# Two graph layers on one core: banks of the projection and context, and VectorE's order in the projection stage

## What was changed

Four things are changed. Group 1 of the projection uses banks 4 to 7 instead of 0 to 3, so project(1) waits for no eviction, project(2) waits for the evictions of group 0, and support(0), which uses banks 4 to 7 too, waits for those of group 1. The context goes to bank 6 or 7 by the parity of the tile, so TensorE waits for the eviction of the tile before the last. In VectorE's projection step the evictions and moments of group k stand ahead of the split of the context of group k+2. At the end the sum of the misses stands ahead of the last two evictions.

```diff
+        def proj_bank(g):
+
+            return 4 if g == 1 else 0
...
-            def context_products(t, m):
+            def context_products(t, b, m):
...
-                        last = pe.matmul(bank(6), pT[m][:, lh * (SC // P) + k, :], VV[:, (SC // P) * m + k, rh, :],
+                        last = pe.matmul(bank(6 + b), pT[m][:, lh * (SC // P) + k, :], VV[:, (SC // P) * m + k, rh, :],
...
                     t = idx(c)
-                    wait_from(pe, context_made, t)
+                    if not isinstance(t, int) or t >= 2:
+                        pe.wait_ge(context_made, t - 1)
...
-                        context_products(t, m)
+                        context_products(t, c[1], m)
...
                 for s in range(GT):
-                    if g:
-                        pe.wait_ge(x1_made, GT * (g - 1) + s + 1)
-                    group_product(0, oT[g % 2], w2p, s, proj_full)
+                    if g >= 2:
+                        pe.wait_ge(x1_made, GT * (0 if g == 2 else g - 1) + s + 1)
+                    group_product(proj_bank(g), oT[g % 2], w2p, s, proj_full)
...
                 for s in range(GT):
-                    if g:
+                    if g == 0:
+                        pe.wait_ge(x1_made, GT + s + 1)
+                    else:
                         pe.wait_ge(support_hi, GT * (g - 1) + s + 1)
                         pe.wait_ge(support_lo, GT * (g - 1) + s + 1)
                     group_product(4, h2T[g % 2], w1p, s, support_full)
...
             project(0)
+            pe.wait_ge(context_made, NT)
             project(1)
             pe.wait_ge(w1_back, 16)
-            pe.wait_ge(context_made, NT)
...
-                    dve.tensor_scalar(o32, bank(6), linv[:, 1:2], None, ALU.mult).then_inc(context_made, 1)
+                    dve.tensor_scalar(o32, bank(6 + c[1]), linv[:, 1:2], None, ALU.mult).then_inc(context_made, 1)
...
-                dve.scalar_tensor_tensor(X[:, s, :], bank(s), col(I_O), X[:, s, :], ALU.mult, ALU.add).then_inc(x1_made, 1)
+                dve.scalar_tensor_tensor(X[:, s, :], bank(proj_bank(g) + s), col(I_O), X[:, s, :], ALU.mult, ALU.add).then_inc(x1_made, 1)
...
             def projection_step(k):
+                if k < NG:
+                    group_moments(k)
                 if k + 2 < NG:
                     lower_context(k + 2)
                 if k < NG:
-                    group_moments(k)
                     normalise2(k)
...
             conv_step(NT // 2 - 1, 1)
-            conv_out(NT // 2 - 1, 0)
-            conv_out(NT // 2 - 1, 1)
-
-
             dve.wait_ge(adj_compared, NT)
             dve.tensor_reduce(miss2[:, 0:1], miss[:], AX_X, ALU.add).then_inc(misses_summed, 1)
+            conv_out(NT // 2 - 1, 0)
             dve.wait_ge(misses_shared, 1)
             dve.tensor_scalar(flag[:], miss2[:, 1:2], 1.0, None, ALU.min).then_inc(flag_made, 1)
+            conv_out(NT // 2 - 1, 1)
```

## The computation

```python
h = relu(layernorm(x))
q = h @ Wq.T + bq;  k = key @ Wk.T + bk;  v = value @ Wv.T + bv
s = (q @ k.T) / 64 * adj
s = where(abs(s) < 1e-5, -1e9, s)
x = x + (softmax(s) @ v) @ Wm.T + bm      # Wv and Wm are multiplied together first
h = relu(layernorm(x))
out = x + adj @ (h @ weight) + bias
```

## Baseline

| | |
|---|---|
| time, median of 3 | 2169.69 us (2168.28 to 2170.07) |
| profiled execution | 2167.19 us, span 2165.4 us, granted clock 0.989 |
| PE busy | 2113.1 us, 98% |
| DVE busy | 1314.9 us, 61% |
| ACT busy | 633.5 us, 29% |

### Profiler output for the unedited kernel

One profiled execution on the slowest core, in us unless ns is written; L12 is line 12 of the kernel. 1 busy time (PEld: TensorE's weight loads), 2 busy tenths in 40 slices (PEclk: granted clock), 3 DMA queues, 4 the chain that ended last, 5 costly groups with the idle time before them and its releaser, 6 DMA issues.

```text
span 2165.4 us, 24672 instructions
## 1 busy us (share of the span) xinstructions
PE 2113.1 (98%) x9736; PEld 970.2 (45%) x9736; DVE 1314.9 (61%) x1588; ACT 633.5 (29%) x784; POOL 147.7 (7%) x107
## 2 busy tenths in 40 slices
PE   8987999999999999999999999999799999999998
PEld 4444444444444444444444444444344444444443
DVE  4877766556556556656655655655478655555553
ACT  4868433322322333332242333233122100000000
POOL 0332000000000000000000000001365000000000
PEclk9998999999999999999999999999999999999999
DMA  6856463453453354354345345335899999999994
GB/s 225 303 215 243 115 162 88 115 147 87 107 148 94 96 133 120 87 123 138 87 112 150 87 106 144 98 93 117 236 283 219 256 255 266 263 263 267 265 267 123
DMA packets 531050, 362.87 MB, mean 168 GB/s; under 512 B 470337, under 2 KB 470337, under 8 KB 522305
## 3 DMA queue, kind: packets, MB, share of 16 engines
q1 hardware_dynamic: 531008, 362.33, 60.7%
HBM read 209.20 MB, written 35.65 MB: 113 GB/s over the span
## 4 chain that ended last, share of the span: by engine, by line
PE 63%; issue 24%; DVE 5%; DMA 3%; ACT 2%; POOL 1%; SPq 1%; POOLq 0%; ACTq 0%; DVEq 0%
PE ps L726 28%; PE ps L706 28%; PE ps L745 5%; POOL work_region L553 1%; PE ps L599 1%; DMA work_region<-in_L_gnn_value_dram 1%; DMA work_region<-work_region 1%; PE ps L606 1%; DVE work_region L1217 1%; DVE key_region L1197 1%; DVE rmax L1219 1%; SPq L443 1%; DMA work_region<-o_scr 1%; DVE value_region L1202 1%; DVE work_region L1252 0%
## 5 line engine op out<-in xcount | busy, mean ns | idle before, releaser
L726 PE MATMUL ps<-key_region,work_region 128*128 128x512 f16 x3072 | 671.5, 380 | 4.3 <-DVE work_region L1252 3.6
L706 PE MATMUL ps<-value_region,work_region 128*128 128x512 f16 x3072 | 670.0, 380 | 2.3 <-DVE work_region L1282 2.3
L726 PEld LDWEIGHTS ps<-key_region,work_region 128*128 128x128 f16 x3072 | 301.0, 98 | 367.7 <-DVE work_region L1252 4.6
L706 PEld LDWEIGHTS ps<-value_region,work_region 128*128 128x128 f16 x3072 | 300.9, 98 | 366.3 <-DVE work_region L1282 2.8
L789 PE MATMUL ps<-key_region,value_region 128*128 128x512 f16 x2048 | 442.2, 379 | 0.0
L956 ACT ACTIVATE work_region<-work_region 128x1024 f32<-128x1024 f32 x128 | 135.2, 1057 | 651.9 <-DVE work_region L1252 647.0
L1223 DVE TENSOR_TENSOR work_region<-work_region 128x1024 f16<-128x1024 f32 x128 | 156.8, 1225 | 254.5 <-ACT work_region L976 254.5
L789 PEld LDWEIGHTS ps<-key_region,value_region 128*128 128x128 bf16 x2048 | 200.4, 98 | 241.6
L1252 DVE SCALAR_TENSOR_TENSOR work_region<-ps,r_s,work_region 128x512 f32<-128x512 f32 x256 | 190.8, 748 | 179.3 <-PE ps L726 178.7
L964 ACT ACTIVATE work_region<-work_region,nbias,sc 128x1024 f32<-128x1024 f32 x128 | 158.5, 1238 | 129.5 <-DVE nbias L1272 128.9
L1217 DVE TENSOR_TENSOR work_region<-work_region 128x1024 f32<-128x1024 f32 x128 | 157.8, 1233 | 4.4
(11 more groups left out here) (124 smaller groups left out, 976.7 us busy)
## 6 DMA issues: line engine op xcount, KB each, us to landing
work_region<-in_adj_dram SPq DMA_DIRECT2D x64, 2048.0 KB, 8.4
work_region<-in_L_gnn_value_dram SPq DMA_DIRECT2D x16, 1024.0 KB, 7.8
work_region<-in_x_dram SPq DMA_DIRECT2D x11, 1024.0 KB, 7.8
value_region<-in_L_gnn_key_dram SPq DMA_DIRECT2D x8, 1024.0 KB, 9.8
q_scr<-work_region SPq DMA_DIRECT2D x8, 1024.0 KB, 5.4
work_region<-q_scr SPq DMA_DIRECT2D x32, 256.0 KB, 8.1
o_scr<-work_region SPq DMA_DIRECT2D x32, 256.0 KB, 8.3
work_region<-o_scr SPq DMA_DIRECT2D x8, 1024.0 KB, 5.9
```

The costliest lines, as they stand in the source:

```text
L706: last = pe.matmul(bank(6), pT[m][:, lh * (SC // P) + k, :], VV[:, (SC // P) * m + k, rh, :], start=(m == 0 and k == 0 and i == 0), stop=( ...
L726: last = pe.matmul(bank(n % 4), qT[s[1]][:, lh, a, :], KT[:, rh, a, n * D:(n + 1) * D], start=(i == 0), stop=(i == 3 * DB - 1))
```

## Forecast, written ahead of the run

TensorE was taken as the bound through the end of project(2), set by group 2's transpose: 7.0 us there, plus 0.2 us or so at the tail. Forecast 2162.5 us, 8 times in 10 between 2158.0 and 2167.0.

## Timing with the edit

About level: a run takes 0.37% less time than it did.

The changed kernel takes 2160.81 us (2159.48 to 2163.0), against 2169.5 us (2167.24 to 2170.07) for the kernel before in the same comparison, six runs each. The ratio is 0.9963, with a 95% interval of 0.995 to 0.9976, so it is faster by 5.2 to 10.8 us. The profiled execution has a span of 2158.5 us, against 2165.4.

What follows compares the result with a forecast made beforehand.

Steps and rivals of the forecast that it cites:

- The start of project(2): Projection stage: project(2) waits for group 2's DMA transpose, landing between 1561 and 1563.8, and starts at about 1562.4 us.
- The term for the stage: Context-to-projection change: project(2) ends at 1575.1 instead of 1582.1 us, a gain of 7.0 us.
- the tail: End of the program: the flag is made earlier, but the last store stays behind the last eviction; 0.2 us or so.
- The step on the turned h2: Ahead of support(0): its turned h2 should be there, since VectorE reaches its split some 5 us earlier.
- the slow start of project(2): Projection stage: after idle time project(2) runs slow, about 12.7 us, and ends at 1575.1 us.
- project(0): Start of the projection: without the 2.27 us wait ahead of the last context tile, it starts at about 1532.4 us.
- From there on the products follow without a pause: TensorE after project(2): products run on without a pause to the end, so project(2)'s end, 7.0 us earlier, counts.
- The way to a slower time: Groups 3 and 4: late transposes idle TensorE repeatedly at a lowered clock, ending at about 2175 us; slower given 0.04.

## Review

### Why the prediction was right, and which of its steps were not

The kernel became faster, from 2169.5 to 2160.81 us (5.2 to 10.8 us by the interval), where 2162.5 us was forecast in a range of 2158.0 to 2167.0. The cause that the runs show: in the old order VectorE's evictions of a projection group stood behind its split of a later context group, which waits for ScalarE and a transfer, and TensorE waited for them ahead of project(1) and project(2). In VectorE's timeline before, the split of group 2 and the evictions of group 0, then the split of group 3 and the evictions of group 1:

```profile
1546.66 2.29 DVE L1231 TENSOR_TENSOR work_region<-work_region 128x2048 f16<-128x2048 f32 x1 [11.00 <-ACT work_region L942]
1548.88 1.40 DVE L1301 SCALAR_TENSOR_TENSOR work_region<-ps,sc,work_region 128x512 f32<-128x512 f32 x2
1566.36 2.28 DVE L1231 TENSOR_TENSOR work_region<-work_region 128x2048 f16<-128x2048 f32 x1
1568.56 1.40 DVE L1301 SCALAR_TENSOR_TENSOR value_region<-ps,sc,value_region 128x512 f32<-128x512 f32 x2
```

VectorE waited 11.00 us at the split while the products of group 0 were made, and project(1) started at 1549.76, behind the first eviction. In the changed kernel the first eviction of group 0 starts at 1533.82. The new order of VectorE, put alone into the kernel before, gives all of the stage's gain: from the start of context tile 30 to the first product of the last stage it takes 221.70 us, the whole change 221.72 us and the kernel before 227.60 us. With the new banks and the old order the stage takes 227.64 us. So the other parts of the change add nothing to the stage, alone or beside the new order. These are single profiled executions; in timed runs the kernel with the order alone gained 5.8 us, the one with the new banks and the old order 1.7 us.

**The start of project(2) was forecast rightly.** The prediction said that the waits for evictions would go, but that project(2) would then wait for the turned context of group 2, whose transpose is issued behind the store of the last context tile; it would start at about 1562.4 and end at 1575.1 us. (This is the third group of the stage, which the prediction calls the second.) It started at 1563.25, when the transpose landed, 9.0 us after its issue, and its successor at 1575.51. With SyncE's wait for that store moved behind the transpose, project(2) started another 3.6 us earlier, so the store and the transpose were the bound. The term for the stage was 7.0 us, and the stage gave 5.88 us; that the total came out nevertheless is in part luck, since the tail gave more than was forecast. The step on the turned h2 held too: VectorE's split of h2 started 5.6 us earlier, at 1558.27 instead of 1563.91, and support(0) did not wait.

**The clock.** The prediction took 12.7 us for the slow start of project(2), from rows in which 48 products after a pause took 12.21 and 12.78 us instead of 10.52; it took 12.42 after a pause of 12.05 us. The granted clock was 1.00 up to the pause, 0.59 in it (1551.2 to 1563.2 us), 0.50 from 1563.2 to 1566.0, 0.83 from 1566.0 to 1569.4 and 1.00 behind that. So TensorE came out of the pause at the lower of its two levels, 1.2 GHz, and went back to 2.4 GHz while it worked. The longer pause cost no more than the shorter ones. The Trainium skill's page TensorE: Matmul & The Clock Gate, in "Wait — 56ns, not 53.3ns?", gives 426.7 ns from the start of one matmul to that of the next at N = 512 at the lower clock and N / 2.4 GHz + about 2.5 ns at the higher. The trace agrees for the higher: 48 products of 512 columns take 10.36 us from start to start, 216 ns each.

**project(0) was forecast 2 us late.** The prediction took only the wait of 2.27 us off its start and had it at 1532.4; it was 1530.31. The last context tile had also run slow behind that wait, 22.58 us instead of 20.88, at a granted clock of 0.92. The miss cost nothing, since the time ran into the wait for the transpose. A second context bank gave the stage nothing with the old order either: with it and the tail as the only changes, the stage took 228.15 us, since project(1) then waited 9.09 us for evictions instead of 4.53.

**"From there on the products follow without a pause" was no fact to build on.** The prediction took it from the trace before, where it held because TensorE came late. With the old order put back and all else of the change kept, project(2) started as early as in the changed kernel, but project(3) waited 4.47 us for the evictions of group 2 and ran 1.7 us slow; the stage took 227.64 us, so nothing was gained. The trace before has the row for it, in VectorE's timeline:

```profile
1587.57 2.29 DVE L1231 TENSOR_TENSOR work_region<-work_region 128x2048 f16<-128x2048 f32 x1 [6.29 <-ACT work_region L942]
1589.78 1.40 DVE L1301 SCALAR_TENSOR_TENSOR value_region<-ps,sc,value_region 128x512 f32<-128x512 f32 x2
```

The first eviction of group 2 was done at about 1590.5 (half of a pair that starts at 1589.78) and project(3) started at 1592.42: 1.9 us of slack, where TensorE was to come 7 us earlier. The forecast total held because the same change also moves these evictions ahead of the split. The prediction did not use that: it spoke only of the waits ahead of project(1) and project(2), so on this step it was lucky. With the new order kept for group 2 and later groups only, and the banks changed, project(3) did not wait and the stage took 223.40 us. So with the new banks 4.2 of the 5.9 us come through group 2 and later ones, and the other 1.7 us through groups 0 and 1, as shorter waits of support(1) (1.9 us in that kernel, 0.25 us in the changed one).

**The way to a slower time was real in kind.** The prediction named late transposes in groups 3 and 4. A transpose of group 3 that lands 12.76 us after its issue is what holds the split, and in the old order the evictions:

```profile
1571.25 12.76 DMA work_region<-work_region
1584.02 0.02 issue
1584.04 0.02 ACTq L948
1584.05 0.04 issue
1584.09 1.91 ACT work_region L949
1586.00 0.02 issue
1586.02 2.29 DVE work_region L1238
```

These pieces are from the chain of waits of the changed kernel. The same split starts 6.9 us behind the first eviction of its step (1579.11) instead of ahead of it, and so delays none of them. Repeated pauses did not come: one wait of 0.25 us is left behind project(2). With project(2) brought forward another 3.6 us, project(3) did wait for this transpose, for 0.51 us.

**The tail was mis-sized.** The prediction gave it 0.2 us, since the last store stays behind the last eviction. From the start of the last eviction to the end of the span, two profiles with the old tail have 6.43 and 6.39 us, and six with the new one 4.82 to 5.85, on average 5.30: about 1.1 us less. Only the order of the sum, the flag and the last two evictions differs there. The step that failed is that the store sets the end. Before, VectorE made the flag, which TensorE, ScalarE, SyncE and VectorE itself wait for at their end, only behind the last eviction:

```profile
2158.97 0.75 DVE L1378 SCALAR_TENSOR_TENSOR work_region<-ps,sc,work_region 128x512 f32<-128x512 f32 x1 [13.06 <-PE ps L789]
2160.39 0.15 DVE L1400 TENSOR_SCALAR flag<-miss 128x1 int32<-128x1 f32 x1 [0.58 <-POOL miss L581]
```

In all eight profiles the last store is issued 0.78 us after the start of the last eviction. In the six with the new tail it takes 2.7 to 3.8 us to land, and the span ends 1.3 to 1.4 us after the landing each time. In the two with the old tail it lands after 2.0 us, but the span ends only some 3.6 us after that, 4.8 to 4.9 us after the flag. So the times point to the flag as what set the end with the old tail, and to the store with the new one.

The two profiled spans differ by 6.9 us, and the stage, the tail and the 0.27 us ahead of the stage account for all of it. The medians differ by 8.7 us. The profiled execution of the kernel before, with 2167.19 us, was 2.3 us faster than the median of its kind, and that of the changed kernel 0.5 us; these 1.8 us lie within the interval and have no cause that a run shows.

### What to carry to other kernels

When a change brings an engine forward by some microseconds, read in the old trace, for the next groups as well, how long before their use each buffer and bank was released; a wait that does not show there may have less slack than the gain. On an engine whose queue is in order, put what another engine needs next ahead of what waits for a transfer. And find the first point that the change does not move (here a transpose behind a store): time won before it, by second banks or removed waits, was worth nothing here.

### What the runs showed of the hardware

Some instructions of VectorE and GpSimd slow each other down when they overlap, and others do not. In VectorE's timeline before, the four normalisations of group 1 (L1330) come after GpSimd's four additions, 1569.44 to 1574.38:

```profile
1575.10 1.91 DVE L1330 TENSOR_SCALAR value_region<-value_region,mv,rs 128x512 f32<-128x512 f32 x4
```

In the changed kernel they overlap:

```profile
1570.21 4.71 DVE L1337 TENSOR_SCALAR value_region<-value_region,mv,rs 128x512 f32<-128x512 f32 x4
```

The normalisations take 4.71 us instead of 1.91, so the change lengthens VectorE's step by 2.8 us. No more than the 0.25 us that support(1) waits can have reached TensorE. GpSimd's four additions take 7.33 us instead of 4.94, but for another reason. The first of them runs beside VectorE's split of the context, which has two inputs in SBUF; GpSimd's timeline from 1566.86 to 1568.0 us and VectorE's:

```profile
1566.86 3.29 POOL L580 TENSOR_TENSOR value_region<-value_region,work_region 128x512 f32<-128x512 f32 x1
```

```profile
1566.75 2.28 DVE L1238 TENSOR_TENSOR work_region<-work_region 128x2048 f16<-128x2048 f32 x1
```

It takes 3.29 us, where one of them took 1.27 us before, and the split is no longer than elsewhere (2.28 us). The other three, beside the normalisations, take 1.3 to 1.5 us each. VectorE's evictions, which read a bank, and its statistics do not take part: before, they run beside the four additions of 4.94 us, and an eviction takes 0.73 us there, as it does elsewhere (0.74 us).

The Trainium skill's page SBUF — State Buffer, in "Who interferes with whom", has a rule for this: a port pair that both engines use, held by one of them for a whole instruction while the other is blocked, and `tensor_scalar` among the operations that can take it. The trace agrees for the normalisations: beside an addition one takes 1.44 us, about as long as the addition, against 0.55 us alone.
